# Masks, norm means and the gate's bias in the feed-forward part of a fused vision and text layer

## The chip, the cores and the metric

One Trainium2 chip, one core. The metric is the time of one execution on the device, in microseconds. Before the change it is 1642.63 us, the median of three runs (1641.8 to 1645.17).

## What is computed

Sixteen images of 224 x 224 are cut into patches and mapped to 196 tokens of width 64; 512 text tokens follow, so a batch element is a sequence of 708 tokens. A linear attention comes first, then the feed-forward block that this change touches. Each sublayer is preceded by a layer norm and added back to its input.

```python
def _L0_ffn_ref(x, ...):           # nh = 4 heads, ne = 4 experts, d = 16
    sx = jnp.einsum('bsh,ndh->bnsd', x, hl_w) + hl_b[None, :, None, :]
    pad = sx == 0
    q, k, v = ...                  # q for each expert of a head
    scores = jnp.einsum('bnesd,bntd->bnest', q, k) * d ** 0.5 + causal
    qkv = jnp.einsum('bnest,bntd->bnesd', jax.nn.softmax(scores, axis=-1), v)
    qkv = jnp.where(pad[:, :, None], 0.0, qkv)
    out = jnp.transpose(qkv, (0, 1, 3, 2, 4)).reshape(b, nh, s, ne * d)
    gs = jax.nn.softmax(jnp.einsum('bnsf,nef->bnse', out, gate_w) + gate_b[None, :, None, :], axis=-1)
    mixed = jnp.einsum('bnsed,bnse->bnsd', out.reshape(b, nh, s, ne, d), gs)
    resid = sx[jnp.arange(nh), jnp.arange(nh)]
    hn = layernorm(mixed + resid, ln_g, ln_b)
    fx = jnp.transpose(hn, (0, 2, 1, 3)).reshape(b, s, nh, d)
    pm = fx == 0
    hx = jax.nn.relu(jnp.where(pm, 0.0, fx @ fc1_w.T + fc1_b))
    hx = jnp.where(pm, 0.0, hx @ fc2_w.T + fc2_b)
    fout = layernorm(hx + fx, fnorm_g, fnorm_b).reshape(b, s, h)
    fg = jax.nn.softmax(fout @ fgate_w.T, axis=-1)
    return (fout.reshape(b, s, nh, d) * fg[..., None]).reshape(b, s, h)
```

## The kernel before

The kernel has two stages. The first, some 130 us long, makes the tokens and the linear attention for pairs of batch elements. The second is a software pipeline over the 16 batch elements: `schedule` runs `iteration(it, ...)` on every engine, and one iteration works on four batch elements at once. `C` is attention for element `it` (scores, exponentials, causal mask, weighted sums), `M` finds the row maxima of the scores of element `it + 1`, `A` makes norm and projections of element `it + 2`, and `D1` runs the gate, the mixture and the feed-forward of element `it - 1`. The first iterations are woven into the first stage, and the last ones have only `C` and `D1`, then `D1` alone.

An iteration has 88 slots, 22 for each of the four heads. In every slot TensorE makes one piece of scores (L1159) into a ring of two PSUM banks, which ScalarE's exponential (L630) empties, and one piece of score maxima (L1174, with a causal mask added at L1177) into a ring of three banks, which VectorE's maximum (L811) empties. TensorE waits in order for the bank that it needs. Everything else is set between these pieces by a slot number written by hand, and each engine runs its program in that order; a wait holds up what stands behind it on the same engine. Dependencies are semaphores; the steps of VectorE are counted in groups (`MAX_STEPS`, `NORM_STEPS`, `FF_STEPS`), and `done(engine, step, times)` waits for one of them.

The steps that the change touches, with tokens on the 128 partitions and (head, tile) = 24 groups along the free dimension:

- Gate, slots 16 to 24 (`DEN_AT` = 16): GpSimd forms 4 x 4 products per group into `GL` (L547); VectorE sums them over experts (L929, `gate_logits`), adds the bias (L932, `gate_biased`), takes the maximum (L937) and subtracts it (L940, `gate_sub`); ScalarE's exponential (L705) follows.
- Inner norm, used twice, as y in front of the feed-forward from slot 33 and as z behind it from slot 63: sum (L849), mean (L852), centring (L855), ScalarE's square into `GL` (L709), variance sum (L858), GpSimd's power -1/2 (L563, L566), then norm, gain and bias (L861, L864, L867). The norm of element `it + 2` has the same form at slots 1 to 9: L893, `a_mean` L896, L899, ScalarE's L662.
- Masks: `fx_mask` (L963) marks where the feed-forward's input is not zero, token by token, for the second layer; `fxt_mask` (L968) does the same on the turned input, in halves, for the first layer. TensorE turns the input (L1227) in two halves at slots 49 and 50, ScalarE copies each out (L715), TensorE multiplies (L1304), and VectorE applies relu and mask into `HXT` (L974). The second layer's product leaves PSUM at L980 (`fc2`).
- GpSimd's other work is the causal mask on each key tile of each head (L507), the low parts of the projections (L536, L538), the mixture's products (L555) and the output.

Of the kernel before, what the change touches and what calls it, by code (L numbers as in the profile page):

```python
# [19 lines left out]
P = 128  # L20
# [111 lines left out]
for _i in range(TILES):  # L132
# [35 lines left out]
NORM_STEPS = (  # L168
    "a_sum", "a_mean", "a_centred", "a_var", "a_norm"
)  # L170
FF_STEPS = (
    "den_rec", "gate_logits", "gate_biased", "gate_max", "gate_sub", "gate_sum", "gate_den", "gate_rec",
    "mix_w", "mixture", "y_in", "y_sum", "y_mean", "y_centred", "y_var", "y_norm", "y_gain", "y_out",
    "fx_mask", "fc2", "z_in", "z_sum", "z_mean", "z_centred", "z_var", "z_norm", "z_gain", "z_out",
    "fg_logits", "fg_max", "fg_sub", "fg_sum", "fg_rec", "fgate"
# [14 lines left out]
def build(nc, a, out):  # L190
    ctx = ExitStack()
    with ctx:
        signals = {}

        def S(name):

            if name not in signals:
                signals[name] = ctx.enter_context(nc.semaphore(name))
            return signals[name]

        def sb(name, shape, dt=F32, stack=ctx):
            return stack.enter_context(nc.sbuf_tensor(name, shape, dt))
# [61 lines left out]
        RAW = sb("RAW", [P, HEADS, TILES, SELC])  # L264
        GL = sb("GL", [P, HEADS * TILES, EXPERTS, EXPERTS])
        MIXP = sb("MIXP", [P, HEADS * TILES, D, EXPERTS])
        Y = sb("Y", [P, HEADS * TILES, D])
        YC = sb("YC", [P, HEADS * TILES, D])
        FX = sb("FX", [P, TILES, HEADS, D])
        FM = sb("FM", [P, TILES, HEADS, D], BF16)  # L270
        FO = sb("FO", [P, TILES, HEADS, D])
# [215 lines left out]
        def _(pool):  # L487
# [12 lines left out]
            def iteration(it, p, C, M, A, D1, prev_a, first, slots=range(SLOTS)):  # L500
# [9 lines left out]

                for slot in slots:
                    if A:
                        b = it + 2
# [27 lines left out]
                    if D1:  # L541
                        b = it - 1
                        if slot == DEN_AT + 1:

                            pool.wait_ge(S("raw"), HEADS * (b + 1))
                            done(pool, "den_rec", b + 1)
                            pool.tensor_tensor(GL[:, :, :, :].rearrange("p k g e -> p k e g"), RAW[:, :, :, RAWC:SELC].rearrange("p n t (e g) -> p (n t) e g", e=EXPERTS),  # L547
                                               RD.rearrange("p k (e o) -> p k e o", o=1).broadcast_to((P, HEADS * TILES, EXPERTS, EXPERTS)),
                                               ALU.mult).then_inc(S("gate_parts"), 1)
                        for n in range(HEADS):  # L550
                            if slot == DEN_AT + 9 + n:

                                done(pool, "mix_w", b + 1)
                                k6 = slice(n * TILES, (n + 1) * TILES)
                                pool.tensor_tensor(MIXP[:, k6, :, :].rearrange("p k d e -> p k e d"),  # L555
                                                   RAW[:, n, :, 0:RAWC].rearrange("p t (e c) -> p t e c", e=EXPERTS)[:, :, :, 0:D],
                                                   W4[:, k6, :].rearrange("p k (e o) -> p k e o", o=1).broadcast_to((P, TILES, EXPERTS, D)),
                                                   ALU.mult).then_inc(S("mixed"), 1)
                        for name, at, v in (("y", Y_AT + 4, 6), ("z", Z_AT + 4, 12)):
                            if slot == at:  # L560
                                done(pool, f"{name}_var", b + 1)
# [57 lines left out]
        def _(act):  # L619
            def iteration(it, p, C, M, A, D1, prev_a, first, slots=range(SLOTS)):  # L620
# [25 lines left out]
                for slot in slots:  # L646
# [54 lines left out]
                    if D1:  # L701
# [4 lines left out]
                        for name, at in (("y", Y_AT + 2), ("z", Z_AT + 2)):  # L706
                            if slot == at:
                                done(act, f"{name}_centred", b + 1)
                                act.activation(GL[:, :, :, :].rearrange("p k e g -> p k (e g)"), YC[:, :, :], ACT.Square  # L709
                                               ).then_inc(S(f"{name}_squared"), 1)  # L710
# [85 lines left out]
        def _(dve):  # L796
            def stage(ins, name):

                ins.then_inc(S(STEPS[name][0] if name in STEPS else name), 1)


            def iteration(it, p, C, M, A, D1, prev_a, first, slots=range(SLOTS)):
# [40 lines left out]
                def inner_norm(name, b, slot, at, src, v, gain, bias, dst):  # L843
# [3 lines left out]
                    if slot == at:  # L847
                        done(dve, f"{name}_in", b + 1)
                        stage(dve.reduce_sum(S1[:, v - 3, :], src, AX.X), f"{name}_sum")  # L849
                    if slot == at:  # L850
                        done(dve, f"{name}_sum", b + 1)
                        stage(dve.tensor_scalar(S1[:, v - 2, :], S1[:, v - 3, :], 1.0 / D, None, ALU.mult), f"{name}_mean")  # L852
                    if slot == at + 1:
                        done(dve, f"{name}_mean", b + 1)
                        stage(dve.tensor_tensor(YC[:, :, :], src, s1(v - 2), ALU.subtract), f"{name}_centred")  # L855
                    if slot == at + 3:
                        dve.wait_ge(S(f"{name}_squared"), b + 1)
                        stage(dve.reduce_sum(S1[:, v - 1, :], GL[:, :, :, :].rearrange("p k e g -> p k (e g)"), AX.X), f"{name}_var")  # L858
                    if slot == at + NORM_LAG:
# [12 lines left out]
                for slot in slots:  # L872
# [13 lines left out]
                    if A:  # L886
# [3 lines left out]
                        if slot == 1:  # L890
                            if it_static(it) == -2:
                                dve.wait_ge(S("h2_done"), 1)
                            stage(dve.reduce_sum(S1[:, 0, 0:TILES], h, AX.X), "a_sum")  # L893
                        if slot == 2:
                            done(dve, "a_sum", b + 1)
                            stage(dve.tensor_scalar(S1[:, 16, 0:TILES], S1[:, 0, 0:TILES], 1.0 / E, None, ALU.mult), "a_mean")  # L896
                        if slot == 3:
                            done(dve, "a_mean", b + 1)
                            stage(dve.tensor_tensor(AC[:, :, :], h, s1(16), ALU.subtract), "a_centred")  # L899
                        if slot == 6:  # L900
# [19 lines left out]
                    if D1:  # L920
# [6 lines left out]
                        if slot == DEN_AT + 3:  # L927
                            dve.wait_ge(S("gate_parts"), b + 1)
                            stage(dve.reduce_sum(LG, GL[:, :, :, :], AX.X), "gate_logits")  # L929
                        if slot == DEN_AT + 3:  # L930
                            done(dve, "gate_logits", b + 1)
                            stage(dve.tensor_tensor(LG.rearrange("p (n t) g -> p n t g", n=HEADS), LG.rearrange("p (n t) g -> p n t g", n=HEADS),  # L932
                                                    GB[:, :, :].rearrange("p n (t g) -> p n t g", t=1).broadcast_to((P, HEADS, TILES, EXPERTS)),
                                                    ALU.add), "gate_biased")
                        if slot == DEN_AT + 4:
                            done(dve, "gate_biased", b + 1)
                            stage(dve.reduce_max(S1[:, 17, :], LG, AX.X), "gate_max")  # L937
# [22 lines left out]
                        inner_norm("y", b, slot, Y_AT, Y[:, :, :], 6, LNG, LNB, FX[:, :, :, :].rearrange("p t n d -> p n t d"))  # L960
                        if slot == Y_AT + NORM_LAG + 3:
                            done(dve, "y_out", b + 1)
                            stage(dve.tensor_scalar(FM[:, :, :, :], FX[:, :, :, :], 0.0, None, ALU.not_equal), "fx_mask")  # L963
                        for c, at in enumerate(FX_AT):
                            if slot == at + OUT_LAG:
                                lo, hi = halves(PADDED)[c]
                                dve.wait_ge(S("fxt"), 2 * b + c + 1)
                                stage(dve.tensor_scalar(FMT[:, lo:hi], FXT[0:E, lo:hi], 0.0, None, ALU.not_equal), "fxt_mask")  # L968
                        for c, at in enumerate(FC1_AT):
# [6 lines left out]
                        if slot == FC2_AT + 1:  # L976
                            dve.wait_ge(S("fc2_psum"), b + 1)
                            done(dve, "fx_mask", b + 1)
                            flat = lambda x: x[:, :, :, :].rearrange("p t n d -> p (t n d)")
                            stage(dve.tensor_tensor(Y[:, :, :].rearrange("p k d -> p (k d)"), PS[:, MISC, 0:TILES * E], flat(FM), ALU.mult), "fc2")  # L980
                        if slot == FC2_AT + 2:
# [483 lines left out]
```

## Time and profile before

| | |
|---|---|
| median of 3 runs | 1642.63 us (1641.8 to 1645.17) |
| profiled execution | 1642.18 us, of which the span is 1640.1 |
| TensorE matmuls | 1422.0 us busy, 87% of the span |
| VectorE | 1301.0 us, 79% |
| ScalarE | 935.6 us, 57% |
| GpSimd | 717.5 us, 44% |
| mean granted clock of TensorE | 0.967 of full speed |

A busy share is an average over all stages, and a busy TensorE is one that has a matmul under way, not one at its peak. What an instruction costs is read from the stage it stands in: from the engine that waits, from what ended that wait, and from the chain of waits, which follows the work that ended last back to the start, each step to what released it. Lines such as L811 are lines of the kernel. In the rows, PE is TensorE, DVE is VectorE, ACT is ScalarE and POOL is GpSimd; `S` is any of the small tiles of statistics.

### The profile page before, as it was taken

The page shows a single profiled execution, that of the slowest core. Times are in us where ns is not written, and L with a number is a line of the kernel's source. Part 1 is how long each engine was busy: PE and PEld are TensorE (multiplying, and loading weights), DVE is VectorE, ACT ScalarE, POOL GpSimd, SP SyncE. Part 2 cuts the span into 40 slices and gives each one's busy share as a digit, 9 for nine tenths or more (in the row PEclk, how much of TensorE's full clock was granted, in tenths as well). Part 3 has the DMA queues.
Part 4 walks back from the last instruction along what each step waited for, and adds up shares of the span by engine and source line. Part 5 has one row for each costly group of instructions (what it writes and reads, how often), then busy time and mean ns, then how long its engine had stood idle before and what let it go on. Part 6 is the DMA issues. An engine that isn't in the chain of part 4 may idle for free.

```text
span 1640.1 us, 33025 instructions
## 1 busy us (share of the span) xinstructions
PE 1422.0 (87%) x12474; PEld 817.1 (50%) x12474; DVE 1301.0 (79%) x2624; ACT 935.6 (57%) x2039; POOL 717.5 (44%) x838
## 2 busy tenths in 40 slices
PE   4996789989898989898999989898989898989852
PEld 3884345545454545454554545454545454544331
DVE  7673787888888898979898888888888989787332
ACT  1543146656565666666565666565656666665730
POOL 6343213344445454535445454444444545442432
PEclk7998799999999999999999999999999999999985
DMA  5202352223232222223232323232322222230000
GB/s 208 89 31 31 46 69 36 40 35 44 35 44 34 34 32 33 30 34 44 35 44 36 44 35 44 35 44 35 44 35 35 30 35 31 33 40 3 6 5 5
DMA packets 59638, 65.83 MB, mean 40 GB/s; under 512 B 20312, under 2 KB 58200, under 8 KB 58456
## 3 DMA queue, kind: packets, MB, share of 16 engines
q1 hardware_dynamic: 59048, 62.59, 25.9%
q8 instruction: 99, 1.62, 0.4%
q10 hardware_dynamic: 432, 1.13, 0.2%
q14 instruction: 59, 0.48, 0.1%
HBM read 13.31 MB, written 2.90 MB: 10 GB/s over the span
## 4 chain that ended last, share of the span: by engine, by line
PE 50%; DVE 31%; ACT 7%; issue 6%; POOL 5%; SPq 0%; POOLq 0%; ACTq 0%; DVEq 0%
PE PS L1197 12%; DVE NM L811 11%; PE PS L1159 9%; PE PS L1174 8%; PE PS L1209 4%; POOL S L566 4%; ACT PT L630 4%; PE PS L1227 2%; DVE NP L811 2%; DVE OT L840 2%; PE PS L1304 2%; PE PS L1177 2%; DVE Y L955 2%; PE PS L1309 1%; DVE YC L861 1%
## 5 line engine op out<-in xcount | busy, mean ns | idle before, releaser
L630 ACT ACTIVATE PT<-PS 128x392 f32<-128x392 f32 (+3 forms) x1408 | 689.9, 522 | 283.5 <-PE PS L1159 278.7
L811 DVE TENSOR_REDUCE NM<-PS 128x1 f32<-128x452 f32 (+4 forms) x1216 | 690.3, 587 | 164.7 <-PE PS L1174 105.6
L1174 PE MATMUL PS<-KA,QA 125*128 125x452 bf16 (+5 forms) x2048 | 490.7, 292 | 58.8 <-DVE NM L811 28.1
L1159 PE MATMUL PS<-QA,KA 128*128 128x392 bf16 (+3 forms) x1408 | 484.3, 346 | 64.4 <-ACT PT L630 57.6
L507 POOL TENSOR_SCALAR_AFFINE_SELECT PT<-PT 128x512 f32<-128x512 f32 (+1 forms) x384 | 248.3, 656 | 374.6 <-ACT PT L630 373.1
L1197 PE MATMUL PS<-PT,VA 128*32 128x196 f32 (+4 forms) x5120 | 305.9, 366 | 0.4 <-POOL PT L507 0.4
L1174 PEld LDWEIGHTS PS<-KA,QA 125*128 125x128 bf16 (+1 forms) x2048 | 181.5, 100 | 203.6 <-DVE NM L811 93.4
L1159 PEld LDWEIGHTS PS<-QA,KA 128*128 128x128 bf16 (+1 forms) x1408 | 143.8, 103 | 250.8 <-ACT PT L630 162.8
L1177 PE MATMUL PS<-MASKB,IDB 128*128 128x128 bf16 (+3 forms) x896 | 226.7, 253 | 0.0
L1197 PEld LDWEIGHTS PS<-PT,VA 128*32 128x32 f32 x5120 | 137.6, 109 | 151.5 <-issue 124.5
L566 POOL TENSOR_TENSOR S<-S,NEG_HALF 128x24 f32<-128x24 f32 x32 | 137.0, 4281 | 2.7
L811 DVE TENSOR_REDUCE NP<-PS 128x2 f32<-128x392 f32 (+1 forms) x192 | 113.6, 600 | 28.3 <-PE PS L1177 28.1
L1209 PEld LDWEIGHTS PS<-W3S,OT 128*128 128x128 f32 x768 | 102.5, 191 | 27.9 <-ACT NT L644 11.8
L1209 PE MATMUL PS<-W3S,OT 128*128 128x84 f32 x768 | 104.8, 273 | 8.1 <-ACT NT L644 4.7
L1177 PEld LDWEIGHTS PS<-MASKB,IDB 128*128 128x128 bf16 (+1 forms) x896 | 89.5, 100 | 31.0 <-issue 0.2
L679 ACT COPY QR<-PS 128x354 f32<-128x354 f32 x96 | 43.5, 453 | 61.9 <-PE PS L1280 61.9
L840 DVE TENSOR_TENSOR OT<-PS,MT 128x708 f32<-128x708 f32 x64 | 56.9, 889 | 14.8 <-PE PS L1197 12.3
L563 POOL TENSOR_SCALAR S<-S 128x24 f32<-128x24 f32 x32 | 6.7, 211 | 136.6 <-DVE S L858 136.6
L538 POOL TENSOR_TENSOR Q<-QR,Q 128x354 bf16<-128x354 f32 x64 | 63.3, 990 | 5.3
L536 POOL TENSOR_SCALAR Q<-QR 128x354 bf16<-128x354 f32 x64 | 39.5, 617 | 52.8 <-DVE QR L914 50.4
L555 POOL TENSOR_TENSOR MIXP<-RAW,S 128x384 f32<-128x384 f32 x64 | 52.5, 893 | 7.7 <-DVE S L952 6.6
L1280 PE MATMUL PS<-XFT,WQ 128*128 128x354 f32 x128 | 50.6, 477 | 1.1 <-ACT QR L679 1.1
(198 smaller groups left out, 1603.5 us busy)
## 6 DMA issues: line engine op xcount, KB each, us to landing
QA<-Q SPq DMA_DIRECT2D x192, 177.0 KB, 6.4
X<-in_x SPq DMA_DIRECT2D x8, 1176.0 KB, 7.1
KA<-K SPq DMA_DIRECT2D x128, 44.2 KB, 6.8
KA<-K2B SPq DMA_DIRECT2D x64, 44.2 KB, 7.0
MT<-MK SPq DMA_DIRECT2D x64, 44.2 KB, 4.4
out<-OUT SPq DMA_DIRECT2D x16, 160.0 KB
H<-in_txt SPq DMA_DIRECT2D x8, 256.0 KB, 7.4
QA<-NT SPq DMA_DIRECT2D x32, 33.2 KB
```

The source lines that it names most:

```text
L507: pool.affine_select(out=PT[j][0:r, :, 0:r], in_=PT[j][0:r, :, 0:r], pattern=[[0, EXPERTS], [1, r]], compare_op=ALU.is_ge, fill=0.0, base= ...
L538: pool.tensor_tensor(low, src, mid, ALU.subtract).then_inc(S("q3"), 1)
L555: pool.tensor_tensor(MIXP[:, k6, :, :].rearrange("p k d e -> p k e d"), RAW[:, n, :, 0:RAWC].rearrange("p t (e c) -> p t e c", e=EXPERTS)[ ...
L566: pool.tensor_tensor(S1[:, v + 1, :], S1[:, v, :], NEG_HALF, ALU.pow).then_inc(S(f"{name}_rstd"), 1)
L630: act.activation(PT[j][0:r, e0:e0 + ne, lo - j * P:lo - j * P + w], PS[0:r, ring_bank(S_BANKS, p, slot), 0:ne * w].rearrange("p (e w) -> p ...
L811: dve.tensor_reduce(dst, PS[0:r, ring_bank(M_BANKS, 1 - p, slot), 0:ne * w].rearrange("p (e w) -> p e w", e=ne), AX.X, ALU.max, negate=Tru ...
L840: stage(dve.tensor_tensor(OT[:, 0:SEQ], PS[:, PV_BANK:PV_BANK + 2, :].rearrange("p a w -> p (a w)")[:, 0:SEQ], MT[q][:, n, :], ALU.mult), ...
L1159: pe.matmul(PS[0:r, ring_bank(S_BANKS, p, slot), 0:ne * w], KA[p][:, n, j * P:j * P + r], QA[p][:, h0:h0 + ne, lo:lo + w], start=True, sto ...
L1174: mm = pe.matmul(bank[:, e * w:(e + 1) * w], QA[q][0:P - MROWS, n * EXPERTS + e0 + e, s0:s0 + r], KA[q][0:P - MROWS, n, lo:lo + w], start= ...
L1177: mm = pe.matmul(bank.rearrange("p (e w) -> p e w", e=ne)[:, :, w - r:w], IDB[:, 0:r], MASKB[:, 0:r].rearrange("p (e w) -> p e w", e=1).br ...
L1197: mm = pe.matmul(PS[32 * e:32 * e + 32, PV_BANK + bank, at:at + hi - lo], VA[q][0:r, j, n, :], PT[j][0:r, e, lo - j * P:hi - j * P], start ...
L1209: mm = pe.matmul(side(TILES * SELC)[:, t * SELC:(t + 1) * SELC], OT[:, t * P:(t + 1) * P], SEL[:, n, :], start=True, stop=True)
```

## The change

Six edits:

- The means `a_mean`, `y_mean` and `z_mean` are no longer made. The centring instruction takes the sum itself, multiplied by -1/width, in a fused scalar-tensor-tensor instruction.
- `gate_biased` is removed. `GL` gets a fifth column in its innermost dimension, into which GpSimd copies the bias once, in iteration -1; `gate_logits` sums five columns.
- The squares of the inner norms go to `AS`, the buffer of the first norm's squares, since `GL` now holds the bias.
- `fx_mask` and its tile `FM` are removed; `fc2` compares `FX` with zero and multiplies in one fused instruction.
- `fxt_mask` moves from VectorE (slots 49 and 50) to GpSimd (slots 50 and 51), where "not equal to zero" is written as two tests for equality in one instruction.
- Step names are taken from the counted groups, and `gate_max` moves its wait from the bias to the sum.

```diff
-        GL = sb("GL", [P, HEADS * TILES, EXPERTS, EXPERTS])
+        GL = sb("GL", [P, HEADS * TILES, EXPERTS, EXPERTS + 1])
...
-        FM = sb("FM", [P, TILES, HEADS, D], BF16)
...
+                    if slot == 10 and it_static(it) == -1:
+
+                        pool.wait_ge(S("w3_in"), 16)
+                        for n in range(HEADS):
+                            pool.tensor_copy(GL[:, n * TILES:(n + 1) * TILES, :, EXPERTS:EXPERTS + 1].rearrange("p t g o -> p t (g o)"),
+                                             GB[:, n:n + 1, :].broadcast_to((P, TILES, EXPERTS))).then_inc(S("gate_bias"), 1)
...
+                        for c, at in enumerate(FX_AT):
+                            if slot == at + 1:
+                                lo, hi = halves(PADDED)[c]
+                                pool.wait_ge(S("fxt"), 2 * b + c + 1)
+                                at_least(pool, "hxt", 2 * (b - 1) + c + 1)
+                                apart(pool)
+                                pool.tensor_scalar(FMT[:, lo:hi], FXT[0:E, lo:hi], 0.0, 0.0, ALU.is_equal, ALU.is_equal).then_inc(S("fxt_mask"), 1)
+                                pool.wait_ge(S("fxt_mask"), 2 * b + c + 1)
...
-                    if slot == at:
+                    if slot == at + 1:
                         done(dve, f"{name}_sum", b + 1)
-                        stage(dve.tensor_scalar(S1[:, v - 2, :], S1[:, v - 3, :], 1.0 / D, None, ALU.mult), f"{name}_mean")
-                    if slot == at + 1:
-                        done(dve, f"{name}_mean", b + 1)
-                        stage(dve.tensor_tensor(YC[:, :, :], src, s1(v - 2), ALU.subtract), f"{name}_centred")
+                        stage(dve.scalar_tensor_tensor(YC[:, :, :], s1(v - 3), -1.0 / D, src, ALU.mult, ALU.add), f"{name}_centred")
...
-                        if slot == 2:
+                        if slot == 3:
                             done(dve, "a_sum", b + 1)
-                            stage(dve.tensor_scalar(S1[:, 16, 0:TILES], S1[:, 0, 0:TILES], 1.0 / E, None, ALU.mult), "a_mean")
-                        if slot == 3:
-                            done(dve, "a_mean", b + 1)
-                            stage(dve.tensor_tensor(AC[:, :, :], h, s1(16), ALU.subtract), "a_centred")
+                            stage(dve.scalar_tensor_tensor(AC[:, :, :], s1(0), -1.0 / E, h, ALU.mult, ALU.add), "a_centred")
...
+                            dve.wait_ge(S("gate_bias"), HEADS)
                             stage(dve.reduce_sum(LG, GL[:, :, :, :], AX.X), "gate_logits")
-                        if slot == DEN_AT + 3:
+                        if slot == DEN_AT + 4:
                             done(dve, "gate_logits", b + 1)
-                            stage(dve.tensor_tensor(LG.rearrange("p (n t) g -> p n t g", n=HEADS), LG.rearrange("p (n t) g -> p n t g", n=HEADS),
-                                                    GB[:, :, :].rearrange("p n (t g) -> p n t g", t=1).broadcast_to((P, HEADS, TILES, EXPERTS)),
-                                                    ALU.add), "gate_biased")
...
-                        if slot == Y_AT + NORM_LAG + 3:
-                            done(dve, "y_out", b + 1)
-                            stage(dve.tensor_scalar(FM[:, :, :, :], FX[:, :, :, :], 0.0, None, ALU.not_equal), "fx_mask")
-                        for c, at in enumerate(FX_AT):
-                            if slot == at + OUT_LAG:
-                                lo, hi = halves(PADDED)[c]
-                                dve.wait_ge(S("fxt"), 2 * b + c + 1)
-                                stage(dve.tensor_scalar(FMT[:, lo:hi], FXT[0:E, lo:hi], 0.0, None, ALU.not_equal), "fxt_mask")
...
-                            done(dve, "fx_mask", b + 1)
-                            flat = lambda x: x[:, :, :, :].rearrange("p t n d -> p (t n d)")
-                            stage(dve.tensor_tensor(Y[:, :, :].rearrange("p k d -> p (k d)"), PS[:, MISC, 0:TILES * E], flat(FM), ALU.mult), "fc2")
+                            stage(dve.scalar_tensor_tensor(Y[:, :, :].rearrange("p k d -> p (k d)"), FX[:, :, :, :].rearrange("p t n d -> p (t n d)"), 0.0,
+                                                           PS[:, MISC, 0:TILES * E], ALU.not_equal, ALU.mult), "fc2")
```

## Rows read from the trace of the kernel before

**Rows 1.** Busy time by window of one batch: engines' us, clock, DMA share, GB/s.

```profile
867.26:954.46 87.20, 79.66 (x730) 44.10 (x722) 75.22 (x155) 54.56 (x119) 41.05 (x50) 1.00 0.29 37
```

**Rows 2.** The page's chain that ended last, share of the span by engine.

```profile
PE 50%; DVE 31%; ACT 7%; issue 6%; POOL 5%; SPq 0%; POOLq 0%; ACTq 0%; DVEq 0%
```

**Rows 3.** The chain in order of time: start us, us on the chain, what.

```profile
345.04 0.71 DVE FM L963
...
840.67 0.59 DVE S L932
...
855.81 0.18 DVE S L852
...
886.98 0.18 DVE S L852
...
912.63 0.52 DVE S L896
...
1389.19 0.71 DVE FM L963
...
1448.87 0.39 DVE S L932
...
1461.97 0.18 DVE S L852
```

**Rows 4.** Waits, whole span: who waited for whom, us, times, longest.

```profile
ACT GL L709 <- DVE YC L855: 57.9, 30, 10.1
```

**Rows 5.** Timeline of TensorE: start, us, line, names, idle before and releaser.

```profile
843.04 0.39 PE L1159 MATMUL PS<-QA,KA 128*128 128x512 bf16 x1 [0.80 <-ACT PT L630]
...
868.50 0.31 PE L1174 MATMUL PS<-KA,QA 125*128 125x324 bf16 x1 [0.25 <-DVE NM L811]
...
869.28 0.31 PE L1174 MATMUL PS<-KA,QA 125*128 125x324 bf16 x1 [0.24 <-DVE NM L811]
...
917.29 0.36 PE L1174 MATMUL PS<-KA,QA 125*128 125x452 bf16 x1 [0.17 <-DVE NM L811]
```

**Rows 6.** Timeline of VectorE at the gate.

```profile
840.67 0.59 DVE L932 TENSOR_TENSOR S<-S,W3S 128x96 f32<-128x96 f32 x1
841.17 0.55 DVE L811 TENSOR_REDUCE NP<-PS 128x2 f32<-128x392 f32 x1
...
841.92 0.26 DVE L940 TENSOR_TENSOR S<-S 128x96 f32<-128x96 f32 x1
```

**Rows 7.** Groups by line: count, busy us, mean ns of one, idle before.

```profile
L566 POOL TENSOR_TENSOR S<-S,NEG_HALF 128x24 f32<-128x24 f32 x32 | 137.0, 4281 | 2.7
...
L974 DVE SCALAR_TENSOR_TENSOR HXT<-PS,FMT 64x384 f32<-64x384 f32 x32 | 17.3, 541 | 4.9 <-PE PS L1304 4.9
...
L980 DVE TENSOR_TENSOR Y<-PS,FM 128x384 f32<-128x384 f32 x16 | 8.8, 549 | 8.1 <-PE PS L1309 8.1
```

**Rows 8.** Single lines: ns of one as min/median/max, first and last start.

```profile
L932 DVE TENSOR_TENSOR S<-S,W3S x16: 258/586/586, 317.6 to 1590.7; 128x96 f32<-128x96 f32 x16
...
L1063 DVE SCALAR_TENSOR_TENSOR XC<-ST,H x8: 957/1480/2448, 24.9 to 115.1; 128x768 f32<-128x768 f32 x8
...
L536 POOL TENSOR_SCALAR K2B<-QR x32: 482/491/583, 138.4 to 1372.6; 64x354 bf16<-64x354 f32 x32
```

**Rows 9.** Timeline of GpSimd at the gate.

```profile
840.51 1.10 POOL L507 TENSOR_SCALAR_AFFINE_SELECT PT<-PT 128x512 f32<-128x512 f32 x2 [0.92 <-ACT PT L630]
```

**Rows 10.** Timeline of VectorE at the sum of the y norm.

```profile
855.23 0.55 DVE L849 TENSOR_REDUCE S<-Y 128x24 f32<-128x384 f32 x1
```

**Rows 11.** Timelines of ScalarE, VectorE and GpSimd around the masks of the turned input.

```profile
871.87 0.47 ACT L715 COPY FXT<-PS 64x384 f32<-64x384 f32 x1 [0.28 <-PE PS L1227]
...
871.93 0.34 DVE L968 TENSOR_SCALAR FMT<-FXT 64x384 bf16<-64x384 f32 x1
...
874.57 0.64 POOL L507 TENSOR_SCALAR_AFFINE_SELECT PT<-PT 128x512 f32<-128x512 f32 x1 [4.33 <-ACT PT L630]
...
876.75 0.54 DVE L974 SCALAR_TENSOR_TENSOR HXT<-PS,FMT 64x384 f32<-64x384 f32 x1
```

More of the change, by code:

```diff
@@ L168 @@
 NORM_STEPS = (
-    "a_sum", "a_mean", "a_centred", "a_var", "a_norm"
+    "a_sum", "a_centred", "a_var", "a_norm"
 )
 FF_STEPS = (
-    "den_rec", "gate_logits", "gate_biased", "gate_max", "gate_sub", "gate_sum", "gate_den", "gate_rec",
-    "mix_w", "mixture", "y_in", "y_sum", "y_mean", "y_centred", "y_var", "y_norm", "y_gain", "y_out",
-    "fx_mask", "fc2", "z_in", "z_sum", "z_mean", "z_centred", "z_var", "z_norm", "z_gain", "z_out",
+    "den_rec", "gate_logits", "gate_max", "gate_sub", "gate_sum", "gate_den", "gate_rec",
+    "mix_w", "mixture", "y_in", "y_sum", "y_centred", "y_var", "y_norm", "y_gain", "y_out",
+    "fc2", "z_in", "z_sum", "z_centred", "z_var", "z_norm", "z_gain", "z_out",
     "fg_logits", "fg_max", "fg_sub", "fg_sum", "fg_rec", "fgate"
@@ L546, in iteration @@
                             done(pool, "den_rec", b + 1)
-                            pool.tensor_tensor(GL[:, :, :, :].rearrange("p k g e -> p k e g"), RAW[:, :, :, RAWC:SELC].rearrange("p n t (e g) -> p (n t) e g", e=EXPERTS),
+                            pool.tensor_tensor(GL[:, :, :, 0:EXPERTS].rearrange("p k g e -> p k e g"), RAW[:, :, :, RAWC:SELC].rearrange("p n t (e g) -> p (n t) e g", e=EXPERTS),
                                                RD.rearrange("p k (e o) -> p k e o", o=1).broadcast_to((P, HEADS * TILES, EXPERTS, EXPERTS)),
@@ L708, in iteration @@
                                 done(act, f"{name}_centred", b + 1)
-                                act.activation(GL[:, :, :, :].rearrange("p k e g -> p k (e g)"), YC[:, :, :], ACT.Square
+                                act.activation(AS[:, :, :].rearrange("p t (n d) -> p (t n) d", n=HEADS), YC[:, :, :], ACT.Square
                                                ).then_inc(S(f"{name}_squared"), 1)
@@ L849, in inner_norm @@
                         stage(dve.reduce_sum(S1[:, v - 3, :], src, AX.X), f"{name}_sum")
-                    if slot == at:
+                    if slot == at + 1:
                         done(dve, f"{name}_sum", b + 1)
-                        stage(dve.tensor_scalar(S1[:, v - 2, :], S1[:, v - 3, :], 1.0 / D, None, ALU.mult), f"{name}_mean")
-                    if slot == at + 1:
-                        done(dve, f"{name}_mean", b + 1)
-                        stage(dve.tensor_tensor(YC[:, :, :], src, s1(v - 2), ALU.subtract), f"{name}_centred")
+                        stage(dve.scalar_tensor_tensor(YC[:, :, :], s1(v - 3), -1.0 / D, src, ALU.mult, ALU.add), f"{name}_centred")
                     if slot == at + 3:
                         dve.wait_ge(S(f"{name}_squared"), b + 1)
-                        stage(dve.reduce_sum(S1[:, v - 1, :], GL[:, :, :, :].rearrange("p k e g -> p k (e g)"), AX.X), f"{name}_var")
+                        stage(dve.reduce_sum(S1[:, v - 1, :], AS[:, :, :].rearrange("p t (n d) -> p (t n) d", n=HEADS), AX.X), f"{name}_var")
                     if slot == at + NORM_LAG:
@@ L928, in iteration @@
                             dve.wait_ge(S("gate_parts"), b + 1)
+                            dve.wait_ge(S("gate_bias"), HEADS)
                             stage(dve.reduce_sum(LG, GL[:, :, :, :], AX.X), "gate_logits")
-                        if slot == DEN_AT + 3:
+                        if slot == DEN_AT + 4:
                             done(dve, "gate_logits", b + 1)
-                            stage(dve.tensor_tensor(LG.rearrange("p (n t) g -> p n t g", n=HEADS), LG.rearrange("p (n t) g -> p n t g", n=HEADS),
-                                                    GB[:, :, :].rearrange("p n (t g) -> p n t g", t=1).broadcast_to((P, HEADS, TILES, EXPERTS)),
-                                                    ALU.add), "gate_biased")
-                        if slot == DEN_AT + 4:
-                            done(dve, "gate_biased", b + 1)
                             stage(dve.reduce_max(S1[:, 17, :], LG, AX.X), "gate_max")
```

## The prediction

> **What bounds the kernel now.** I read the windows first, cut at one repeated instruction so that one window is one batch: the reader should see that no engine fills the period. TensorE is busy 79.7 of 87.2 us and VectorE 75.2 [rows 1]. So I went to the chain of waits: it runs through TensorE for half of the span and through VectorE for 31% [rows 2]. The two take turns, and what an edit is worth depends on whether its instruction lies on a stretch where VectorE is last. Listing the chain in order of time answers that: `fx_mask` (L963), `gate_biased` (L932) and the means of the inner norms (L852) lie on it in every batch, `a_mean` (L896) in every second one; `fxt_mask` (L968) never does. The mask's pieces repeat 13 times, at a distance of 87.0 us (1044.15 over 12) [rows 3]. In the fourteenth period, with less work on coming batches, part of the gate's add and one mean are left on the chain, and in the fifteenth TensorE and ScalarE lead.
>
> Why a VectorE instruction holds the others up is seen from the waiters. ScalarE squares what the centring step leaves, and sits before that for 57.9 us in 30 waits, 1.9 us each [rows 4]; the exponentials of the scores queue behind it on ScalarE, and TensorE's score matmuls wait for those. The gate has the same shape: its exponential stands in ScalarE's queue, and TensorE then idles 0.80 us for ScalarE [rows 5].
>
> **The change part by part.** The sum is made against the profiled execution, 1642.18 us, of which 1640.1 are the span; the median of the runs is 1642.63, 0.45 more, inside their own spread.
>
> *Gate bias.* The add is removed and the reduction before it runs over five columns, not four. From the start of the add to the start of the next instruction is 0.50 us (840.67 to 841.17) [rows 6]. The reduction grows from 384 to 480 elements; one element's price I take from two fused instructions, 541 ns for 384 elements and, where least disturbed, 957 for 768, or 1.08 ns each [rows 7, 8], so 96 more take 0.10. That gives 0.40, all in front of the exponential, and TensorE's 0.80 of idle time has room for it [rows 5]. Ends: 0.30 to 0.50. The upper one leaves out the extra column, since the add also had to wait for the reduction to finish. The lower comes from GpSimd: the add takes 586 ns in the middle of the kernel and 258 when nothing runs beside it [rows 8], and in its place two GpSimd masks run from 840.51 to 841.61 [rows 9]. With the add gone, `gate_sub`, which starts at 841.92 [rows 6], would start at 841.42 to 841.52, before the second mask's end, and would inherit up to 0.2 of the blocking.
>
> The Trainium skill, "SBUF — State Buffer", section "Who interferes with whom", makes that blocking a rule: a VectorE instruction with two SBUF inputs and a GpSimd instruction that reads SBUF exclude each other for a whole instruction. The 586 against 258 ns agrees. By the rule alone the gate's term would be 0.30 and the forecast 1.3 us later.
>
> *Means of the inner norms.* The -1/16 moves into the centring instruction, which changes from two operands to the fused form. The chain gives 0.18 to the mean [rows 3], and before it VectorE waits 0.03 for the reduction (855.23 + 0.55 to 855.81) [rows 10]: 0.21, of which I take 0.20, since the next instruction then has to start behind a longer one. The same instruction with the same shape serves z: 0.20 again [rows 3]. Both lie ahead of the centring on which ScalarE waits 1.9 us [rows 4], so they pass through. They also start GpSimd's power step, which follows the variance, equally earlier. The fused form I cost at nothing: 541 ns for 384 elements, against 549 for the two-operand form of that width [rows 7]. Upper bound: the fused instruction of the first stage, two SBUF inputs and one of them broadcast as here, with a median of 1480 ns for 768 elements [rows 8], half of which is 0.19 above 549; that would eat each saving. Its shortest, 957, says that this is blocking from outside and not the form, and I take the short one. `fc2` becomes the same form over the same width: nothing.
>
> *Mask of the residual (`fx_mask`).* It fills 0.71 us of the chain [rows 3]. Just behind it TensorE waits for VectorE twice, 0.25 and 0.24 us [rows 5]. After that TensorE runs through to the turns of the feed-forward input. What is late next is TensorE, so I count the 0.49 that it waits, with 0.25 and 0.71 as ends.
>
> *`a_mean`.* In every second period it is blocked and fills 0.52 of the chain [rows 3], but the VectorE stretch ends in a wait of TensorE of only 0.17 [rows 5]. So 0.17 in every second period, 0.09 on average, with 0 and 0.25 as ends.
>
> *`fxt_mask`.* Two instructions of 0.34 us leave VectorE [rows 11] in a stretch where it is not last: 0, with the whole 0.68 as upper end. They go to GpSimd. The nearest row is its two-operation pass over 64 partitions from f32 to bf16, 491 ns for 354 elements, so 0.53 for 384 [rows 8]. What is queued behind: GpSimd now waits in program order for ScalarE's copies of the turned input (the second ends at 872.34), ahead of the causal mask of the next head's first key tile. GpSimd sits idle for 4.33 us there, until 874.57, and the reader of the second half, the instruction that makes `HXT`, starts at 876.75 [rows 11]. Two masks of 0.53 and the causal mask of 0.63 fit. If that cover were gone, 1.06 us a period would be laid on VectorE's instruction at 876.75.
>
> The Trainium skill speaks against this move: "GPSIMD Engine Reference", section "8. Key points", holds that VectorE is structurally about twice as fast at elementwise work. Twice 0.34 would be 0.68, an estimate that still fits the idle time, so by it the sum would be the same; the row of GpSimd's own pass says a little less.
>
> *The rest.* Squares go to another buffer of the same size; the bias columns are copied once, in a period in which GpSimd has no causal masks: 0.
>
> Sum of a period: 0.40 + 0.20 + 0.20 + 0.49 + 0.09 = 1.38 us, 13 times, 17.9. The fourteenth: 0.39 - 0.10 of the gate and one mean, 0.49 [rows 3]. The last batch has VectorE alone on its chain: 0.26 + 0.18 + 0.18 for the add and two means [rows 3, 8], less 0.10, is 0.52; its masks lie beside TensorE's turns. Total 18.9: 1642.2 - 18.9 = 1623.3 us.
>
> **The rivals.** *All of it counts.* If every stretch is as tight as the chain draws it, a period gains 0.50 + 0.20 + 0.20 + 0.71 + 0.25 + 0.68 = 2.54 and the time is 1642.2 - 33.0 - 1.0 = 1608. For it: VectorE's 75 busy us of 87 [rows 1]. Against it: at the mask TensorE's waits are shorter than the instruction.
>
> *TensorE and ScalarE take it back.* Each gain is handed to a stretch that these two lead, and waits for something there that this change does not move: a score bank, a causal mask. Then 0 to 0.2 us a period remain, 1640 to 1642. For it: half of the chain is TensorE's [rows 2]. Against it: TensorE has 7.5 idle us a period [rows 1], and the waits named above are for VectorE, directly or through ScalarE.
>
> *GpSimd is slow at the comparison.* No row shows an equality test there. The power step takes 4281 ns for 24 elements [rows 7], so an operation can be far slower than the pass I took as nearest. The place is the idle 4.33 us [rows 11]: it decides from about 2.1 us a mask on. At 4.28 us each they would hold `HXT` for 2 x 4.28 - 4.33 = 4.2 us in 15 periods: 63 us less the 18.9, or 1686. Against it: the causal mask, itself a comparison, takes 0.55 us for 512 elements [rows 9].
>
> **How the numbers follow.** Forecast 0.70, all of it counts 0.14, taken back 0.10, slow comparison 0.06. The forecast's own range has 13 x 2.54 at one end, and at the other 0.30 + 0.20 + 0.20 + 0.25 less 0.40 for slow fused forms, 0.55 a period or 8.2 in all: 1634. So 1608 to 1634, which also takes in the first rival and holds 0.84. About 0.2% (3.3 us) is what a measurement of this kernel can tell from no change. Faster by more: 0.70 + 0.14 and a little of the third, 0.86; within: 0.08; slower: 0.06.
>
> **What would show it.** In the changed profile: no instruction of 0.59 before the gate's maximum, and TensorE's 0.80 down to about 0.4; ScalarE's wait before the squares shorter by 0.2; neither wait behind `fx_mask`'s old place; GpSimd's two masks of 0.5 to 0.6 us inside the old idle time and no wait for them at `HXT`; a period of about 85.7 us. Wrong would be: a period that shrinks less than 0.5 with those instructions gone (the gain was taken back), masks over 2 us, or `gate_sub` at over 0.4 us.

## The result

The changed kernel takes 1619.95 us, the median of four runs (1619.19 to 1620.88), against 1642.64 for the kernel before, run beside it. The ratio is 0.986, with a 95% interval from 0.985 to 0.988: 22.7 us less, where 19 were forecast. The profiled execution has a span of 1617.9 us, 22.2 less. Its page, the busy times:

```profile
PE 1408.5 (87%) x12410; PEld 820.3 (51%) x12474; DVE 1269.9 (78%) x2512; ACT 936.3 (58%) x2039; POOL 765.9 (47%) x874
```

the chain that ended last, by engine, beside [rows 2]:

```profile
PE 58%; DVE 23%; ACT 8%; issue 5%; POOL 5%; SPq 0%; POOLq 0%; ACTq 0%; DVEq 0%
```

and one window of one batch (its length, then the busy us of PE, PEld, DVE, ACT and POOL, the clock, DMA share and GB/s), beside [rows 1]:

```profile
931.56:1017.07 85.51, 78.53 (x720) 44.41 (x722) 73.04 (x148) 54.64 (x119) 44.09 (x51) 1.00 0.29 38
```

The chain's share on VectorE has fallen from 31% to 23%, and TensorE's has risen from 50% to 58%. (TensorE does the same matmuls as before; 64 of their records, all of one line, are missing from this trace, so its busy time is not to be compared closely.) The means at L852, `gate_biased` and `fx_mask` are gone. GpSimd's busy time has grown by 48 us, which is far more than 32 masks of 0.53. ScalarE still waits before its square, less long, where [rows 4] had 57.9 us in 30 waits:

```profile
ACT AS L722 <- DVE YC L865: 52.0, 30, 9.9
```

That is 0.20 us less at each wait, which is what a mean was said to cost.

**Where in a period it came from.** I set the starts of the same VectorE instructions side by side in the two timelines, batch by batch, and read how far the changed kernel is ahead. At the gate's first instruction of batch 1 it is 0.14 us behind, at that of batch 13 it is 18.22 ahead: 18.36 over 12 periods, 1.53 each. Between the stages of a period the lead grows like this (mean of 12 periods; the rows end at the mixture, at the sum that enters the z norm, at the final gate, and at the next gate):

| us a period | forecast | measured |
|---|---|---|
| gate | 0.40 | 0.42 |
| y mean and `fx_mask` | 0.20 + 0.49 | 0.72 |
| z mean | 0.20 | 0.16 |
| `a_mean` | 0.09 | 0.24 |

Nearly all of the rest of the 22.2 us is 1.08 between the gates of batches 13 and 14, 0.68 and 1.41 in the next two, and 0.59 in the last batch, where 0.52 was forecast. The 1.41 has a section of its own at the end.

### The profile page after: what moved, and what is told of

Its sections match the earlier page's. It is cut to its first block, busy times and chain, and to the rows that moved or that the text cites. A ratio compares the mean times of both kernels' runs of the same rounds, so it can differ in the third digit from the quotient of the medians.

```text
span 1617.9 us, 32919 instructions
## 1 busy us (share of the span) xinstructions
PE 1408.5 (87%) x12410; PEld 820.3 (51%) x12474; DVE 1269.9 (78%) x2512; ACT 936.3 (58%) x2039; POOL 765.9 (47%) x874
## 4 chain that ended last, share of the span: by engine, by line
PE 58%; DVE 23%; ACT 8%; issue 5%; POOL 5%; SPq 0%; POOLq 0%; ACTq 0%; DVEq 0%
PE PS L1191 14%; PE PS L1153 11%; PE PS L1168 9%; DVE NM L824 9%; PE PS L1203 4%; ACT PT L643 4%; POOL S L579 4%; PE PS L1221 3%; PE PS L1171 2%; PE PS L1298 2%; DVE NP L824 2%; DVE Y L958 2%; DVE OT L853 2%; PE PS L1282 1%; PE PS L1303 1%
## 5 line engine op out<-in xcount | busy, mean ns | idle before, releaser
L1168 PE MATMUL PS<-KA,QA 125*128 125x452 bf16 (+5 forms) x2048 | 489.5, 291 | 55.2 <-DVE NM L824 21.0
L1153 PE MATMUL PS<-QA,KA 128*128 128x392 bf16 (+3 forms) x1344 | 460.1, 345 | 60.3 <-ACT PT L643 51.9
L1168 PEld LDWEIGHTS PS<-KA,QA 125*128 125x128 bf16 (+1 forms) x2048 | 183.6, 100 | 181.3 <-DVE NM L824 75.9
L1153 PEld LDWEIGHTS PS<-QA,KA 128*128 128x128 bf16 (+1 forms) x1408 | 143.6, 103 | 247.2 <-ACT PT L643 159.6
L570 POOL TENSOR_SCALAR FMT<-FXT 64x384 bf16<-64x384 f32 x32 | 48.0, 1500 | 28.2 <-ACT FXT L728 27.9
```

The lines of the kernel that those rows point to most:

```text
L1153: pe.matmul(PS[0:r, ring_bank(S_BANKS, p, slot), 0:ne * w], KA[p][:, n, j * P:j * P + r], QA[p][:, h0:h0 + ne, lo:lo + w], start=True, sto ...
L1168: mm = pe.matmul(bank[:, e * w:(e + 1) * w], QA[q][0:P - MROWS, n * EXPERTS + e0 + e, s0:s0 + r], KA[q][0:P - MROWS, n, lo:lo + w], start= ...
```

## The experiments

**The gate alone.**

```diff
-        GL = sb("GL", [P, HEADS * TILES, EXPERTS, EXPERTS])
+        GL = sb("GL", [P, HEADS * TILES, EXPERTS, EXPERTS + 1])
...
-                            stage(dve.tensor_tensor(LG..., GB..., ALU.add), "gate_biased")
```

> The kernel before with the gate's part alone (bias as fifth column, add removed, squares of the inner norms in the other buffer). Theory, that each part is worth what VectorE's chain shows at its own place and that the parts add: 0.40 us a period by the forecast, 0.46 by the two traces compared at the gate, in 13 periods plus a few tenths in the last three: 6 to 7 us faster, 1636. Rival, that a single part is taken back by TensorE or ScalarE and only all parts together make a gain: under 2 us.

Measured: ratio 0.9972 (0.9960 to 0.9984), which of 1643 us is 4.6 less (2.6 to 6.6), under the 6 to 7 expected; the rival's "under 2" is excluded. By the starts of the gates of batches 1 and 13 it gains 0.43 us a period, all of it between the gate and the mixture, and nothing in any other stage; in the first it is nothing, and from the second on 0.47 in each. So the part holds its gain alone, and TensorE and ScalarE don't take it back. The forecast's 0.40 was near.

**The means of the inner norms alone.**

```diff
-                        stage(dve.tensor_scalar(S1[:, v - 2, :], S1[:, v - 3, :], 1.0 / D, None, ALU.mult), f"{name}_mean")
-                        stage(dve.tensor_tensor(YC[:, :, :], src, s1(v - 2), ALU.subtract), f"{name}_centred")
+                        stage(dve.scalar_tensor_tensor(YC[:, :, :], s1(v - 3), -1.0 / D, src, ALU.mult, ALU.add), f"{name}_centred")
```

> The kernel before with the means of the two inner norms folded into the centring alone. Theory: 0.20 for y and 0.20 for z in 13 periods, 0.2 in the fourteenth, 0.4 in the last batch: 5.8 us faster, 1637. Rival, that the fused form is slower than the two-operand form when GpSimd works beside it: under 3 us, with centring instructions of 600 ns and more. Second rival, that the 15th period's gain of 1.4 us seen in the changed kernel hangs on the earlier start of the z norm: 7.2 us.

Measured: ratio 0.9965 (0.9951 to 0.9979), in the same way 5.7 us less. Per period 0.38: 0.20 in y's stage, 0.19 in z's. The group of the fused centring (count, busy us, mean ns) shows that the form costs nothing:

```profile
L852 DVE SCALAR_TENSOR_TENSOR YC<-S,Y 128x384 f32<-128x384 f32 x32 | 17.9, 559 | 0.1
```

559 ns against 549 for two operands [rows 7]. The bound of 740, half of the first stage's median, did not come; what lengthened that median is not shown by this run. The second rival, 7.2 us from the fifteenth period, lies inside the interval of the ratio (3.4 to 8.1 us), but that period's gain is explained in the last section, and not by the z norm.

**The second layer's mask alone.**

```diff
-                            stage(dve.tensor_scalar(FM[:, :, :, :], FX[:, :, :, :], 0.0, None, ALU.not_equal), "fx_mask")
...
-                            stage(dve.tensor_tensor(Y..., PS[:, MISC, 0:TILES * E], flat(FM), ALU.mult), "fc2")
+                            stage(dve.scalar_tensor_tensor(Y..., FX..., 0.0, PS[:, MISC, 0:TILES * E], ALU.not_equal, ALU.mult), "fc2")
```

> The kernel before with the second layer's mask folded into the fused instruction alone. Theory as forecast, that TensorE's two waits of 0.25 and 0.24 behind the mask are what is regained: 13 x 0.49 = 6.4 us faster, 1636. Rival, that the whole piece of the chain counts: 13 x 0.71 = 9.2, 1633. Second rival, that half of it is absorbed: 13 x 0.25 = 3.3, 1639.

Measured: ratio 0.9955 (0.9943 to 0.9968), 7.4 us less. The interval holds both 6.4 and the rival's 9.2; the traces decide, with 0.52 a period: 0.49 was forecast, and the whole piece of 0.71 does not count. The changed kernel shows why. In front of the two waits of 0.25 and 0.24 [rows 5] the kernel before had these score matmuls:

```profile
867.92 0.33 PE L1159 MATMUL PS<-QA,KA 128*128 128x392 bf16 x1
...
868.71 0.33 PE L1159 MATMUL PS<-QA,KA 128*128 128x392 bf16 x1
```

TensorE's timeline at the same place in the changed kernel:

```profile
858.42 0.30 PE L1168 MATMUL PS<-KA,QA 125*128 125x324 bf16 x1
...
858.62 0.33 PE L1153 MATMUL PS<-QA,KA 128*128 128x392 bf16 x1
858.78 0.30 PE L1168 MATMUL PS<-KA,QA 125*128 125x324 bf16 x1
...
859.27 0.34 PE L1153 MATMUL PS<-QA,KA 128*128 128x392 bf16 x1
859.45 0.30 PE L1168 MATMUL PS<-KA,QA 125*128 125x324 bf16 x1
```

Each maxima matmul (L1168) now starts 0.16 to 0.18 us behind its score matmul (L1153): neither wait is left. But the second score matmul comes 0.49 after the maxima matmul before it, not directly behind. In the chain (start, us on the chain, what) it follows ScalarE's exponential:

```profile
858.62 0.61 ACT PT L643
...
859.27 0.34 PE PS L1153
```

The next in line was ScalarE, close behind VectorE, and it kept the last 0.2. The starts give the same gain: from the first score matmul to the second maxima matmul it was 1.36 us (867.92 to 869.28) and is 0.83 (858.62 to 859.45), 0.53 less.

**The first layer's mask on GpSimd alone.**

```diff
+                                pool.tensor_scalar(FMT[:, lo:hi], FXT[0:E, lo:hi], 0.0, 0.0, ALU.is_equal, ALU.is_equal).then_inc(S("fxt_mask"), 1)
...
-                                stage(dve.tensor_scalar(FMT[:, lo:hi], FXT[0:E, lo:hi], 0.0, None, ALU.not_equal), "fxt_mask")
```

> The kernel before with the first layer's mask moved from VectorE to GpSimd alone. Theory, that VectorE is not last there and GpSimd's two passes of 1.5 us lie in its idle time: no difference, 1642 to 1643. Rival, that VectorE's relief counts: 13 x 0.54 = 7 us faster. Second rival, that the passes hold up the causal masks: 0.2 us and more a period slower, 1645 and above.

Measured: ratio 1.0004 (0.9995 to 1.0013): no difference, as the theory has it. The traces resolve a small loss: 0.03 to 0.05 us in eleven of twelve periods and 0.34 in one, 0.06 on average, 0.05 of it in the stage of the z norm. It goes with TensorE's weight loads waiting more often for causal masks. First the row of the kernel before (total us, times), from the view of the causal mask's line, then the waits of this kernel:

```profile
  PEld PS L1197: 6.6, 26
```

```profile
PEld PS L1200 <- POOL PT L507: 11.2, 37, 0.8
```

**The first norm's mean alone.**

```diff
-                            stage(dve.tensor_scalar(S1[:, 16, 0:TILES], S1[:, 0, 0:TILES], 1.0 / E, None, ALU.mult), "a_mean")
-                            stage(dve.tensor_tensor(AC[:, :, :], h, s1(16), ALU.subtract), "a_centred")
+                            stage(dve.scalar_tensor_tensor(AC[:, :, :], s1(0), -1.0 / E, h, ALU.mult, ALU.add), "a_centred")
```

> The kernel before with the mean of the first norm folded into its centring alone. The two traces put 0.48 us on this place in every second period, where the forecast had 0.17. Theory, that the mean there waits for a run of GpSimd's causal masks and that its whole 0.5 us counts: 0.24 a period, 3.1 us faster, 1639.5. Rival, that TensorE's wait of 0.17 is all that can be regained: 1.2 us. Second rival, that the gain came only with the other parts: none.

Measured: ratio 0.9988 (0.9979 to 0.9997), which is 2.0 us less (0.5 to 3.5) and holds the expected 3.1 as well as the first rival's 1.2. The traces decide: 0.49 us in every second period and nothing in the others, 0.25 on average. The first rival falls. The pair of matmuls whose wait of 0.17 I had counted [rows 5] follows here, first its score matmul before, then the pair in this kernel:

```profile
916.78 0.34 PE L1159 MATMUL PS<-QA,KA 128*128 128x392 bf16 x1
```

```profile
914.33 0.34 PE L1156 MATMUL PS<-QA,KA 128*128 128x392 bf16 x1
914.50 0.35 PE L1171 MATMUL PS<-KA,QA 125*128 125x452 bf16 x1
```

Before, the maxima matmul started 0.51 us after its score matmul (917.29 less 916.78); now it starts 0.17 after. So 0.34 was lost there, of which the row's idle time showed 0.17, because the score matmul's own 0.34 covers the rest. Another 0.14 was lost three slots earlier, where two score matmuls stood 0.50 apart and now stand 0.36, with no idle time printed at all. Before, then here:

```profile
914.60 0.33 PE L1159 MATMUL PS<-QA,KA 128*128 128x384 bf16 x1
...
915.10 0.34 PE L1159 MATMUL PS<-QA,KA 128*128 128x384 bf16 x1
```

```profile
912.28 0.33 PE L1156 MATMUL PS<-QA,KA 128*128 128x384 bf16 x1
...
912.64 0.32 PE L1156 MATMUL PS<-QA,KA 128*128 128x384 bf16 x1
```

**The first layer's mask back on VectorE, in the changed kernel.** The edit is that of the fourth experiment, reversed.

> The changed kernel with the first layer's mask back on VectorE. Theory, that the move is worth nothing: 1620, within 1. Rival, that VectorE's relief counts there: 7 us slower, 1627. Second rival, that GpSimd's 3.0 us a period hold up causal masks: faster than the changed kernel by 2 us or more.

Measured: 1618.95 us, ratio to the kernel before 0.9856 (0.9842 to 0.9869), 1 us under the changed kernel, with overlapping intervals. By the traces it gains 0.01 to 0.06 us in eleven of twelve periods and 0.34 in one, 0.07 on average. The theory stands, with the small loss of the fourth experiment found from the other side; TensorE's waits for causal masks are down again:

```profile
PEld PS L1188 <- POOL PT L506: 6.3, 25, 0.8
```

Of the versions that were run this has the lowest median, by less than the runs can tell, and it is the simpler one.

**GpSimd's mask made twice.**

```diff
+                                pool.tensor_scalar(FMT[:, lo:hi], FXT[0:E, lo:hi], 0.0, 0.0, ALU.is_equal, ALU.is_equal).then_inc(S("fxt_mask0"), 1)
+                                pool.wait_ge(S("fxt_mask0"), 2 * b + c + 1)
                                 pool.tensor_scalar(FMT[:, lo:hi], FXT[0:E, lo:hi], 0.0, 0.0, ALU.is_equal, ALU.is_equal).then_inc(S("fxt_mask"), 1)
```

> The changed kernel with each of GpSimd's two masks of the first layer made twice over, so that a mask takes 3.2 us in place of 1.5. Theory, the point of 2.1 us a mask given with the forecast: 2 x 3.2 - 4.33 = 2.1 us late in each of 15 periods, 31 us slower than the changed kernel, 1651. Rival, that the idle time is deeper than that, because the readers can wait: under 0.5 us a period, under 1627.

Measured: 1645.75 us, 25.8 more than the changed kernel and, against the kernel before, 1.0017 (1.0008 to 1.0025). By the traces 1.38 us a period, all of it between the mixture and the z norm's input, and it is `HXT` that waits:

```profile
DVE HXT L971 <- POOL FMT L572: 35.6, 32, 4.8
```

So the cover is real and ends where the forecast put the danger. The price is lower than the 2.1 expected, and the traces say why. First `HXT`'s second half in the changed kernel (its mask, at L570 below, ends at 865.38), then the end of the mask and the same instruction here:

```profile
866.90 0.54 DVE L969 SCALAR_TENSOR_TENSOR HXT<-PS,FMT 64x384 f32<-64x384 f32 x1
```

```profile
874.41 1.49 POOL L572 TENSOR_SCALAR FMT<-FXT 64x384 bf16<-64x384 f32 x1
```

```profile
876.00 0.55 DVE L971 SCALAR_TENSOR_TENSOR HXT<-PS,FMT 64x384 f32<-64x384 f32 x1 [1.31 <-POOL FMT L572]
```

In the changed kernel the mask was ready 1.52 us early, and 0.10 is what passes between the two when `HXT` waits, so 1.42 were to spare. The second pair adds 3.14 us in front (2 x 1.57, the distance of two masks), which makes `HXT` 1.7 late; 0.3 of that is made up on the way to the z norm, and 1.4 reach it. At these prices the whole change would have been lost to a comparison twice as slow.

**A cheaper operation in GpSimd's pass.**

```diff
-                                pool.tensor_scalar(FMT[:, lo:hi], FXT[0:E, lo:hi], 0.0, 0.0, ALU.is_equal, ALU.is_equal).then_inc(S("fxt_mask"), 1)
+                                pool.tensor_scalar(FMT[:, lo:hi], FXT[0:E, lo:hi], 1.0, 0.0, ALU.mult, ALU.add).then_inc(S("fxt_mask"), 1)
```

> The changed kernel with multiply by 1 and add 0 in place of the two tests for equality in GpSimd's pass, same tiles; the mask then holds the input itself, so the first layer's masking is left out and replaced by a product. It prices the form. Theory, that the operation sets GpSimd's time: 0.53 us a pass, as in its passes over the projections, in place of 1.5. Rival, that the tile sets it: 1.5 us. The time stays at 1620, since the passes are covered either way.

Measured: one run of 1619.56 us, near the 1620 expected. The line of GpSimd's mask (min/median/max ns), in the changed kernel and then here:

```profile
L570 POOL TENSOR_SCALAR FMT<-FXT x32: 1487/1497/1518, 348.6 to 1589.1; 64x384 bf16<-64x384 f32 x32
```

```profile
L570 POOL TENSOR_SCALAR FMT<-FXT x32: 504/505/506, 349.0 to 1588.4; 64x384 bf16<-64x384 f32 x32
```

The operation sets the time, not the tile: two tests for equality cost three times a multiply and an add. By the traces this kernel is also 0.05 us a period ahead of the changed one, in each of twelve periods, and the weight loads wait for causal masks as seldom as in the kernel before:

```profile
PEld PS L1191 <- POOL PT L506: 6.3, 25, 0.8
```

So the steady part of the small loss comes from the length of GpSimd's comparison, and not from the move. (With the mask made twice these waits are 25 as well, 6.4 us: there `HXT` holds the period up, and the count says nothing.) The single periods of 0.34 are not explained.

**Together.** By the traces the parts alone give 0.43 + 0.38 + 0.52 + 0.25 - 0.06 = 1.52 us a period; all of them in one kernel give 1.53. They add, by the period. The ratios can't show it: the parts make 4.6 + 5.7 + 7.4 + 2.0 - 0.7 = 19.0 us against 22.7 together, with 1.5 to 2.3 us of uncertainty on each; and each of the five single parts has at least one fall of TensorE's clock in its profiled execution, the changed kernel none (last section).

## Why the forecast was right, step by step

*That the chain decides.* Right. `fx_mask`, the gate's add and the means lay on it and each was worth something alone; `fxt_mask` lay off it and was worth nothing, whichever engine made it.

*The gate, 0.40 between 0.30 and 0.50.* Right. The gate in the changed kernel, on VectorE:

```profile
831.44 0.64 DVE L937 TENSOR_REDUCE S<-GL 128x96 f32<-128x480 f32 x1
832.00 0.56 DVE L824 TENSOR_REDUCE NP<-PS 128x2 f32<-128x392 f32 x1
832.47 0.24 DVE L940 TENSOR_REDUCE S<-S 128x24 f32<-128x96 f32 x1
832.75 0.32 DVE L943 TENSOR_TENSOR S<-S 128x96 f32<-128x96 f32 x1
```

and the first matmul of TensorE that waits behind it:

```profile
833.93 0.39 PE L1153 MATMUL PS<-QA,KA 128*128 128x512 bf16 x1 [0.40 <-ACT PT L643]
```

The fifth column made the reduction 0.10 us longer, as costed. `gate_sub` takes 0.32 where it took 0.26 [rows 6]: the blocking by GpSimd that the lower end allowed for is there, but with 0.06, not 0.2. GpSimd's two causal masks there, of which the second ends at 832.97:

```profile
831.86 1.11 POOL L506 TENSOR_SCALAR_AFFINE_SELECT PT<-PT 128x512 f32<-128x512 f32 x2 [0.92 <-ACT PT L643]
```

`gate_sub` starts 0.22 us before that end, as the lower end of the forecast had it, and ends 0.10 behind it. In the kernel before the add ended as closely behind the first of its two masks:

```profile
840.51 0.63 POOL L507 TENSOR_SCALAR_AFFINE_SELECT PT<-PT 128x512 f32<-128x512 f32 x1 [0.92 <-ACT PT L630]
```

(841.26 against 841.14). So the price of the block is not the whole overlap, which the lower end had added to the instruction's own time. TensorE's 0.80 [rows 5] is down by 0.40. By the Trainium skill's rule of the shared port ("SBUF — State Buffer", "Who interferes with whom") the forecast had the term at 0.30; both rows agree with the rule that one waits for the other, and the price here is 0.06.

*The means, 0.20 each.* Right: 0.20 and 0.19 alone, and the fused form's upper bound did not come.

*`fx_mask`, 0.49 of its 0.71.* The size was right, with 0.52 alone, but in part by luck. The step "what is late next is TensorE" was wrong: ScalarE's exponential was. And the two printed waits understate what TensorE lost: by the starts the maxima matmuls stood 0.58 and 0.57 behind their score matmuls, where 0.16 and 0.18 remain, so 0.81 was lost there. Of this 0.53 came back, and ScalarE kept the rest. The two errors nearly cancel.

*`a_mean`, 0.09.* The term that was mis-sized: 0.25. The blocking and its recurrence in every second period were read rightly; the step that failed is "the VectorE stretch ends in a wait of TensorE of only 0.17". The idle time of a row leaves out what the matmul before still covers; the chain's own 0.52 [rows 3] was near. Six delays of 0.48 in thirteen periods are 2.9 us where 13 x 0.09 = 1.2 was counted: 1.7 of the 3.3 us by which the profiled execution gained more than the forecast. The fifteenth period (below) is most of the rest.

*`fxt_mask` on GpSimd, 0.53 a pass and 0 in the sum.* The price was wrong by a factor of three, 1.50 us, since the nearest row was of another operation. Its place was right, and so was the sum, to 0.06 a period. The masks and the causal masks between them in the changed kernel:

```profile
861.57 1.51 POOL L570 TENSOR_SCALAR FMT<-FXT 64x384 bf16<-64x384 f32 x1 [1.33 <-ACT FXT L728]
863.28 0.64 POOL L506 TENSOR_SCALAR_AFFINE_SELECT PT<-PT 128x512 f32<-128x512 f32 x1 [0.20 <-POOL FMT L570]
863.89 1.49 POOL L570 TENSOR_SCALAR FMT<-FXT 64x384 bf16<-64x384 f32 x1
865.57 0.64 POOL L506 TENSOR_SCALAR_AFFINE_SELECT PT<-PT 128x512 f32<-128x512 f32 x1 [0.20 <-POOL FMT L570]
```

The idle 4.33 us [rows 11] are now nearly full, with 1.3 us in front. The forecast overlooked one thing: the causal mask that stood directly ahead of the idle time,

```profile
869.61 0.63 POOL L507 TENSOR_SCALAR_AFFINE_SELECT PT<-PT 128x512 f32<-128x512 f32 x1
```

now stands behind the first mask, at 863.28, 3.0 us behind the instruction that it used to follow directly. That is most likely where the small loss comes in. The rival of the slow comparison was the right thing to fear: 1.5 us a mask cost nearly nothing, 3.0 cost 1.38 a period. Its point, 2.1, is borne out nearly by chance: the spare 1.42 us in front of `HXT`, shared by two masks, put it at about 2.2 us a mask (an estimate from the trace of the changed kernel), though the cover lasts until `HXT` and not only as long as GpSimd's idle time. The Trainium skill's factor of two ("GPSIMD Engine Reference", "8. Key points") would have given 0.68 against 0.34, an estimate; the trace has 1.50, so the factor is 4.4 here.

*The end.* The thirteenth period gave 1.08 for 1.38, the fourteenth 0.68 where 0.49 was counted, and the last batch 0.59 for 0.52. The fifteenth gave 1.41 where nothing was counted. That is a fall of TensorE's clock that the kernel before has in its profiled execution and the changed kernel has not; whether the change makes it rarer is open.

*All of it counts, and taken back.* Neither came. What stayed behind is 0.2 us of `fx_mask`'s piece of the chain and all of `fxt_mask`.

## What to carry to other kernels

Before costing an instruction on a busy engine, look whether it lies on the chain in order of time; then look at the delay of the engine that waits behind it, from start to start against the undisturbed spacing, and not at the idle time printed with the row. That delay is what can be regained: the first norm's mean gave all of it (0.48), `fx_mask` 0.53 of 0.81, because another engine was close behind. So look for the next one in line as well. The folds into instructions that run anyway gave what they were forecast to give in the inner norms, and the parts, which stand in different stages of a pipeline, added. Moving work off the chain to an idle engine gained nothing here and could have lost much: price its operation by the same operation, not by the same shape.

## What the runs showed of the hardware that was not expected

Here GpSimd's price depended on the operation: 1497 ns for two tests for equality on 64 x 384 elements, 505 for a multiply and an add on the same tiles.

TensorE's clock falls for a few microseconds (3.4, once 6.8) in some executions about 68 to 172 us before the end, where the work on coming batches runs out and TensorE idles more (in the kernel before it is busy for 84% of the time from 1500 to 1560 us, against 91% in [rows 1]). In the kernel before, the turn of the z output comes behind an idle stretch of 1.41 us, and the weighted sums after it run slow:

```profile
1571.22 0.49 PE L1227 MATMUL PS<-IDENT,FO 128*64 128x128 f32 x3 [1.41 <-issue]
...
1572.02 2.54 PE L1197 MATMUL PS<-PT,VA 128*32 128x512 f32 x16
```

In the changed kernel the same place has the same idle stretch, and no fall:

```profile
1551.29 0.49 PE L1221 MATMUL PS<-IDENT,FO 128*64 128x128 f32 x3 [1.46 <-issue]
...
1552.09 1.40 PE L1191 MATMUL PS<-PT,VA 128*32 128x512 f32 x16
```

The windows there, before and then after (the granted clock is the third number from the right):

```profile
1570.00:1575.00 5.00, 3.78 (x24) 1.48 (x25) 1.08 (x2) 1.69 (x4) 0.71 (x1) 0.71 0.00 0
```

```profile
1550.00:1555.00 5.00, 3.37 (x29) 1.71 (x30) 1.15 (x2) 2.67 (x6) 0.78 (x1) 1.00 0.00 0
```

A mean of 0.71 is a stretch at 1.2 GHz among 2.4. It makes 2.54 us of 1.40, and that is most of the 1.41 us of the fifteenth period. The kernel with `fx_mask` alone bears this out: its fall is at the same place as in the kernel before, and its fifteenth period gains nothing (-0.04). The profiled executions with the gate, with the inner means and with GpSimd's mask alone each have one fall some 100 us earlier, behind an idle stretch of 1.55 us, and so has the one with the mask made twice; that with `a_mean` alone has one at either place. The changed kernel, the one with the mask back and the one with the cheaper operation have none before the last 51 to 55 us, which all ten spend at 1.2 GHz, though all ten executions have both idle stretches (1.54 to 1.55 us, and 1.40 to 1.46). So an idle stretch of this length does not decide alone. Of the four kernels with all the edits (one of them with `fxt_mask` back on VectorE) one has a fall, of the other six each has at least one; with one execution of each, whether the edits make it rarer can't be told, and what decides was not tried. 1.4 us in one execution is also why single parts are better compared by their periods than by their medians.
